# Patch embedding, attention and routed experts on one core: sixth patch product's inputs, two split expert products, late routing and the block finish rearranged

## What was changed

In the patch stage the sixth group is transposed into banks 6 and 7 instead of 2 and 3, and copied out by VectorE; the first product is cut in two around the fourth transpose; VectorE's and GpSimd's steps there are in another order. The masks of the first scores are written ahead of the first projection, and the V projection of image 0 stands behind the scores. Among the first four expert blocks, blocks 2 and 3 use the split product; late routing is asked for between the two halves of block 1's hidden layer; and a block's finish takes weight x b2 + residual first and weight x product behind it, where it was product + b2 and then weight x that + residual. Left out of the diff below: the new semaphores, a helper that names the product's bank (`4 + t % 2`, as before), and the place of the class rows' DMA, now behind the first tile's.

```diff
RING = 4
+    WHOLE = 2
     PIECES = 3
...
+        def patch_bank(w):
...
+            return 6 if w == G - 1 else 2 * (w % 2)
...
             pool.wait_ge(ld_z, Z_LOADS)
-            add_ln2_b(0)
-            tile_rstd(0)
-            add_ln2_b(1)
-            add_ln2_b(2)
-            for t in range(1, TILES - 2):
+            pool.wait_ge(px_norm, G)
+            for u in range(WP):
+                add_ln2_b(u)
+            for t in range(TILES - 2):
                 tile_rstd(t)
...
             load_block(3)
-            pool.wait_ge(to_row_done, 1)
-            store_block(0)
             for par in range(2):
...
             load_block(RING)
+            pool.wait_ge(to_row_done, 1)
+            store_block(0)
             for k in range(1, NBLK):
...
             def patch_evict(w):
-                par = w % 2
+                first = patch_bank(w)
                 act.wait_ge(px_T, w + 1)
                 for c in range(PC):
-                    src = bank[2 * par + c // 3][:, (c % 3) * R:(c % 3 + 1) * R]
+                    src = bank[first + c // 3][:, (c % 3) * R:(c % 3 + 1) * R]
                     ins = act.activation(pxT[:, c, w // 2, :, w % 2, :].rearrange("p a (h b) -> p a h b", h=G),
...
-            for w in range(G):
+            for w in range(G - 1):
                 patch_evict(w)
...
             copy_k(0, 1)
+            copy_xnT(1, 1)
             copy_v(0, 0)
-            copy_xnT(1, 1)
...
                 if split:
-                    act.wait_ge(y_ps, k)
+                    if not early(k, WHOLE + 1):
+                        act.wait_ge(y_ps, k)
                     upper_w2(k, e)
...
+            copy_x2T(B - 1)
             expert(0, 0, split=False)
-            copy_x2T(B - 1)
             expert(1, 1, split=False)
             exp_logits(1, FIRST, B)
-            expert(2, 0, split=False)
-            expert(3, 1, split=False)
-            act.wait_ge(blk_ex_done, 2)
             for e in range(X):
                 act.wait_ge(ld_w2[e], 16)
+            expert(2, 0)
+            expert(3, 1)
+            act.wait_ge(blk_ex_done, 2)
             with act.Fori(EARLY // 2, NBLK // 2 - 1) as i:
...
             def patch_T(w):
-                par = w % 2
+                first = patch_bank(w)
                 pe.wait_ge(px_norm, w + 1)
-                if w >= 2:
+                if 2 <= w < G - 1:
                     pe.wait_ge(px_Tcopied, w - 1)
                 for c in range(PC):
-                    ins = pe.transpose(bank[2 * par + c // 3][:, (c % 3) * R:(c % 3 + 1) * R],
+                    ins = pe.transpose(bank[first + c // 3][:, (c % 3) * R:(c % 3 + 1) * R],
                                        pxn[:, w % 4, c * 128:(c + 1) * 128], ident[0:R, 0:R])
...
-            def patch_mm(t):
+            def patch_mm(t, passes=range(PC)):
                 a, u = t // WP, t % WP
-                pe.wait_ge(px_Tcopied, 2 * u + 2)
+                pe.wait_ge(px_Tcopied, min(2 * u + 2, G - 1))
+                if u == WP - 1:
+                    pe.wait_ge(last_Tcopied, 1)
                 if t >= 2:
                     pe.wait_ge(pz_biased, t - 1)
-                for c in range(PC):
+                for c in passes:
                     ins = pe.matmul(bank[4 + t % 2][0:R, 0:E],
                                     pxT[:, c, u, a, :, :].rearrange("p v r -> p (v r)"), w_patch_sb[:, c, :],
                                     start=(c == 0), stop=(c == PC - 1))
-                ins.then_inc(pz_ps, 1)
+                if c == PC - 1:
+                    ins.then_inc(pz_ps, 1)
...
             ins.then_inc(pg_ps, 1)
-            keep_awake(24)
+            keep_awake(21)
             patch_T(0)
...
             patch_T(2)
-            keep_awake(4)
+            keep_awake(2)
             pe.wait_ge(ld_patch, PATCH_LOADS)
-            patch_mm(0)
+            patch_mm(0, range(0, PC // 2))
             patch_T(3)
+            patch_mm(0, range(PC // 2, PC))
             patch_T(4)
+            pe.wait_ge(pg_ready, 1)
             patch_T(5)
...
             patch_mm(2)
-            pe.wait_ge(pg_ready, 1)
             weight_T(0)
...
             norm_T(0, 0)
-            pe.wait_ge(px_Tcopied, G)
+            for g in range(NG):
+                if g >= 2:
+                    pe.wait_ge(pz_biased, TILES - NG + 1 + g)
+                mask(g)
             project_qk(0, 0)
-            project_v(0, 0)
             norm_T(1, 1)
-            pe.wait_ge(pz_biased, TILES)
-            for g in range(NG):
-                mask(g)
             pe.wait_ge(v_ones, 1)
...
                                 ins.then_inc(scores_ps, 1)
+                if early(s, 1):
+                    pe.wait_ge(xnT_copied, 2)
+                    project_v(0, 0)
                 if r is not None:
...
-            def down(k, par):
-                pe.wait_ge(act_split, k - EARLY + 1)
-                pe.wait_ge(y_biased, k - 1)
-                for c in range(FC):
+            def down(k, par, halves=range(2)):
+                if halves[0] == 0:
+                    pe.wait_ge(act_split, k - WHOLE + 1)
+                    pe.wait_ge(blk_done, k - 1)
+                for c in range(halves[0] * FC // 2, (halves[-1] + 1) * FC // 2):
                     if c % (FC // 2) == 0:
-                        pe.wait_ge(w2_split, 2 * (k - EARLY) + c // (FC // 2) + 1)
+                        pe.wait_ge(w2_split, 2 * (k - WHOLE) + c // (FC // 2) + 1)
                     for n, (a, w) in enumerate(((act_up, w2_up), (act_up, w2_low), (act_low, w2_up))):
...
                                         start=(c == 0 and n == 0), stop=(c == FC - 1 and n == 2))
-                ins.then_inc(y_ps, 1)
+                if c == FC - 1:
+                    ins.then_inc(y_ps, 1)
...
                 if half == 0 and not early(k, 2):
-                    pe.wait_ge(y_biased, k - 1)
+                    pe.wait_ge(blk_done, k - 1)
                 pe.wait_ge(gelu_done, 2 * k + half + 1)
...
             block_T(1, 1)
-            hidden(0, 0)
+            hidden(0, 0, [0])
             normed_T(B - 1, (B - 1) % 2)
+            hidden(0, 0, [1])
+            find_logits(B - 1)
             pe.wait_ge(weights_tagged, 1)
...
             hidden(1, 1, [0])
-            find_logits(B - 1)
+            late_ranks()
+            block_T(2, 2)
             hidden(1, 1, [1])
-            block_T(2, 2)
             pe.wait_ge(blk_ex_done, 1)
...
             down_whole(0, 0, e, 0)
-            late_ranks()
             down_whole(0, 0, e, 1)
+            pe.wait_ge(tokens_tagged, 2)
+            tell(OX[:, TELLS:TELLS + 2 * LATE], tagged2, B, 0, 2).then_inc(tokens_ps, 1)
             hidden(2, 2)
...
             down_whole(1, 1, e, 0)
-            pe.wait_ge(tokens_tagged, 2)
-            tell(OX[:, TELLS:TELLS + 2 * LATE], tagged2, B, 0, 2).then_inc(tokens_ps, 1)
             down_whole(1, 1, e, 1)
             hidden(3, 3)
-            e = whole_expert(2)
-            down_whole(2, 0, e, 0)
+            down(2, 0, [0])
             block_T(4, 0)
-            down_whole(2, 0, e, 1)
+            down(2, 0, [1])
             hidden(4, 0)
...
             block_T(5, 1)
-            e = whole_expert(3)
-            down_whole(3, 1, e, 0)
-            down_whole(3, 1, e, 1)
+            down(3, 1)
             with pe.Fori(1, (NBLK - 2) // RING) as i:
...
+            def last_evict():
+                w = G - 1
+                first = patch_bank(w)
+                dve.wait_ge(px_T, w + 1)
+                for c in range(PC):
+                    src = bank[first + c // 3][:, (c % 3) * R:(c % 3 + 1) * R]
+                    ins = dve.tensor_scalar(pxT[:, c, w // 2, :, w % 2, :].rearrange("p a (h b) -> p a h b", h=G),
+                                            src.rearrange("p (a b h) -> p a h b", a=2, h=G),
+                                            pg[:, c // 2, 0, c % 2:c % 2 + 1], pg[:, c // 2, 1, c % 2:c % 2 + 1],
+                                            ALU.mult, ALU.add)
+                ins.then_inc(last_Tcopied, 1)
...
             def tile_stats(t):
...
                 dve.wait_ge(pz_ps, t + 1)
                 dve.wait_ge(pz_biased, t + 1)
...
             tile_stats(0)
+            last_evict()
+            dve.wait_ge(ld_z, Z_LOADS)
             tile_rows(0)
+            tile_stats(1)
             dve.wait_ge(ld_cls, 32)
...
                .then_inc(cls_done, 1)
-            for t in range(1, TILES - 2):
-                tile_stats(t)
-                tile_rows(t)
+            tile_stats(2)
+            tile_rows(1)
+            tile_rows(2)
+            tile_stats(3)
+            tile_rows(3)
...
             ln1_norm(1)
+            ln1_statistics(2, LN1_GROUPS[2], LN1_PLACES[2])
             tile_rows(TILES - 2)
-            ln1_statistics(2, LN1_GROUPS[2], LN1_PLACES[2])
             tile_stats(TILES - 1)
...
                 dve.wait_ge(gelu_done, 2 * k + 2)
-                dve.wait_ge(y_ps, k)
```

(72 more changed lines are left out.)

## What the kernel has to compute

```python
# tokens: 16 images, patches of 16 x 16 x 3 = 768 values
z = layernorm(patches, ln1_g, ln1_b)
z = einsum('bnp,pe->bne', z, W_proj) + b_proj
z = layernorm(z, ln2_g, ln2_b)
z = concatenate([cls, z], axis=1) + pos_emb
h = concatenate([z, txt], axis=1)                 # (16, 114, 256)

# attention: 16 heads of 16, causal
q, k, v = split(layernorm(h) @ w_attn.T)
h = h + softmax(mask(q @ k.T * 16 ** -0.5)) @ v @ w_proj.T

# experts: top 1 of 8, hidden layer of 1024
x = layernorm(h).reshape(-1, 256)
probs = softmax(x @ gate_w)
e, weight = argmax(probs), max(probs)
h = h + weight * (gelu(x @ w1[e] + b1[e]) @ w2[e] + b2[e])
```

## Baseline

| what | value |
|---|---|
| median of 3 runs | 374.13 us (373.35 to 374.80) |
| profiled execution, its own time | 374.77 us |
| its span in the profile | 372.6 us |
| PE busy | 340.5 us, 91% |
| DVE busy | 280.1 us, 75% |
| ACT busy | 208.1 us, 56% |
| POOL busy | 110.6 us, 30% |
| granted TensorE clock, 46 to 190 us | 1.00 |
| the same, 200 to 210 us and 210 to 220 us | 0.67 and 0.83 |
| split of an activation block, upper part (L1591), mean | 695 ns |
| split of half a w2 block, lower part (L1599), mean | 1218 ns |

### Its profile

How to read it: one execution, slowest core, us unless ns; L and a number is a source line. 1 busy time by engine, 2 the same in 40 slices (tenths; PEclk the granted TensorE clock), 3 DMA queues, 4 the chain that set the end, 5 groups by cost and what they waited for, 6 DMA issues and landing times.

```text
span 372.6 us, 9667 instructions
## 1 busy us (share of the span) xinstructions
PE 340.5 (91%) x3302; PEld 301.3 (81%) x3302; DVE 280.1 (75%) x570; ACT 208.1 (56%) x502; POOL 110.6 (30%) x192
## 2 busy tenths in 40 slices
PE   4979989999999999999975899999999999999991
PEld 2657677888888888888853799999999999999991
DVE  1866679998998999888997347356877877878860
ACT  1481366777666666666662253354755656656540
POOL 5542522222222222231003302404324325234221
PEclk9999999999999999999996699999999999999998
DMA  7471079910000000000006577847556557463000
GB/s 190 148 244 45 22 229 350 341 57 26 25 23 24 25 25 25 25 25 27 27 28 256 186 289 270 289 142 257 187 162 249 202 183 266 158 235 110 29 2 0
DMA packets 24349, 50.33 MB, mean 135 GB/s; under 512 B 2130, under 2 KB 14587, under 8 KB 24195
## 3 DMA queue, kind: packets, MB, share of 16 engines
q1 hardware_dynamic: 20699, 41.56, 33.4%
q0 software_dynamic: 2816, 7.64, 6.2%
q10 hardware_dynamic: 808, 0.79, 0.7%
HBM read 43.78 MB, written 6.62 MB: 135 GB/s over the span
## 4 chain that ended last, share of the span: by engine, by line
PE 75%; DVE 7%; ACT 5%; DMA 5%; issue 4%; POOL 1%; DVEq 1%; POOLq 0%; ACTq 0%
PE bank L1077 16%; PE bank L1089 11%; PE bank L895 7%; PE bank L967 6%; DMA rows_room<-token_rows,from_row 5%; PE bank L1102 5%; PE bank L990 4%; PE bank L1041 4%; PE bank L834 4%; PE bank L901 3%; PE bank L1048 3%; PE bank L1006 3%; ACT experts L635 3%; PE bank L815 2%; ACT w_ring L726 2%
## 5 line engine op out<-in xcount | busy, mean ns | idle before, releaser
L1077 PE MATMUL bank<-blkT,w_ring 128*128 128x128 f32 x704 | 84.8, 280 | 0.0
L1077 PEld LDWEIGHTS bank<-blkT,w_ring 128*128 128x128 f32 x704 | 83.3, 197 | 0.2
L782 ACT ACTIVATE rows_room<-bank,b1T 128x128 f32<-128x128 f32 x176 | 49.7, 366 | 28.9 <-PE bank L1077 28.9
L772 ACT ACTIVATE w_up<-experts 128x1024 fp32r x34 | 34.1, 1050 | 36.7 <-PE bank L1089 33.4
L732 ACT ACTIVATE w_ring<-w_ring 114x456 f32<-114x456 f32 x64 | 36.3, 582 | 27.7 <-DVE w_ring L1462 27.6
L565 POOL DMA_INDIRECT rows_room<-token_rows,from_row x22 | 22.9, 1042 | 77.8 <-DVE blk_out L1612 71.7
L1455 DVE TENSOR_REDUCE smax<-bank 114x4 f32<-114x456 f32 x64 | 38.7, 626 | 4.1 <-PE bank L990 3.5
L507 POOL TENSOR_TENSOR rs<-mv,eps 114x1 f32<-114x1 f32 (+1 forms) x31 | 5.9, 190 | 115.1 <-DVE mv L1538 96.3
L1599 DVE TENSOR_TENSOR w_low<-experts,w_up 128x1024 fp32r<-128x1024 f32 x34 | 40.0, 1218 | 0.0
L1089 PE MATMUL bank<-w_up,act_up 128*128 128x256 f32 x136 | 39.9, 293 | 0.0
L573 POOL DMA_INDIRECT out_dram<-blk_out,to_row x22 | 28.8, 1311 | 37.1 <-DVE blk_out L1612 31.9
(11 more groups left out here) (179 smaller groups left out, 625.2 us busy)
## 6 DMA issues: line engine op xcount, KB each, us to landing
w_ring<-in_L_ffn_w_dram SPq DMA_DIRECT2D x22, 1024.0 KB, 5.0
experts<-in_L_ffn_w_dram SPq DMA_DIRECT2D x8, 1024.0 KB, 12.0
token_rows<-work SPq DMA_DIRECT2D x16, 228.0 KB
experts<-in_x_dram SPq DMA_DIRECT2D x3, 576.0 KB, 6.8
rows_room<-in_txt_dram SPq DMA_DIRECT2D x1, 1232.0 KB
attn_w<-in_L_ffn_b_dram SPq DMA_DIRECT2D x1, 1024.0 KB, 8.7
experts<-in_L_tok_W_proj_dram ACTq DMA_DIRECT2D x2, 384.0 KB, 5.7
experts<-in_L_attn_w_attn_dram SPq DMA_DIRECT2D x1, 768.0 KB, 4.5
```

The costliest lines, as they stand in the source:

```text
L772: act.activation(w2_up[:, part, :], w2_sb[:, bass.ds(e, 1), part, :], ACT.Copy)\
L782: ins = act.activation(actT[:, par, c, :], bank[2 * par + c // 4][:, c % 4 * 128:(c % 4 + 1) * 128], ACT.Gelu, bias=b1T[:, bass.ds(e * FC ...
L1077: ins = pe.matmul(bank[2 * par + n][:, j * 128:(j + 1) * 128], w1_now[:, slot, c, f * 128:(f + 1) * 128], blkT[:, par, c, :], start=(c == ...
```

## A guess before measuring

TensorE was taken to bound both changed stretches, save where another engine holds it. The terms summed as 374.1 - 1.7 + 1.1 - 0.4 = 373.1 us, put slightly lower at 372.9 us, range 371.2 to 374.7 us.

## Timing with the edit

Change in run time: -0.48%.

| what | before | changed |
|---|---|---|
| median, first comparison (9 runs each) | 374.18 us | 372.39 us (371.49 to 374.40) |
| ratio, 95% interval | | 0.9952 (0.9934 to 0.9970) |
| the same kernel again, in a later comparison (18 and 8 runs) | 374.79 us | 372.84 us, ratio 0.9936 (0.9911 to 0.9961) |
| profiled execution, its own time | 374.77 us | 371.49 us |
| its span | 372.6 us | 369.7 us |

The change makes the kernel 1.8 us faster (2.0 us in the second comparison, by the medians).

The account below looks back on a forecast made before the run.

Parts of the forecast that it names:

- The patch stage: Up to the first scores: TensorE's waits of 1.73 and 0.49 us go, 2.0 us; 1.7 us kept after moved masks and V projection.
- The split products of blocks 2 and 3: First expert blocks: a whole product takes 3.7 us, a split one 3.0 us; two of them save 1.4 us.
- The wait ahead of block 3's product: Expert blocks: VectorE has 7.2 us of work against TensorE's 5.4 us, so block 3's split product starts some 2 us late.
- The late tell's wait: Ahead of expert block 2: the second tell of late routing waits about 0.5 us for its VectorE chain.
- The experts as a whole: First expert blocks, savings and new waits together: 1.1 us longer.
- The loop of later blocks: Steady loop of expert blocks: the finish has two steps as before, so nothing changes.
- The end: After the last product: one finish step of 0.42 us is gone, counted as 0.4 us.

Follow-up runs that it names:

- patch half: Kernel before with only the patch-stage and first-scores edits (including moved masks and V projection), experts as before: 373.68 us against 374.75, ratio 0.9976.
- expert half: Kernel before with only the expert edits (split products in blocks 2 and 3, late routing moved forward, new finish order), patch stage as before: 375.01 us, ratio 1.0014.

## Review

### Why the prediction was right, and where its terms were off

The main cause of the 1.8 to 2.0 us is the patch stage. TensorE's waits for the copies of the patch groups, 1.73 and 0.49 us, fell to 0.21 us, the first scores of attention started at 43.5 us instead of 45.3, and attention handed this on to its end, 1.9 us earlier in the profiled pair (197.86 us, before 199.80). With the patch half of the change alone the kernel measured 0.9976 of the time before (0.9958 to 0.9994); with the expert half alone 1.0014 (0.9998 to 1.0030), where a loss of 1.0 us ahead of block 5, a gain of 0.5 us at the end and a smaller one in the loop of later blocks cancel, as told below. The forecast sum was a gain of 1.7 us in the patch stage and a loss of 0.7 us in all behind it, 373.1 us, put at 372.9; measured were 372.4 and 372.8 us.

The patch stage. The forecast had 2.0 us less waiting and kept 1.7 of them after the moved masks and V projection. The mechanism is right, the 1.7 us is in part luck. From the first patch product to the transposes of the first image it is 20.0 us in all six traces with the new patch stage and 22.2 us in both with the old one: 2.1 us less, as forecast. But the masks, moved ahead of the first projection, held it: the fourth waited 1.39 us for VectorE's bias of the sixth product. From those transposes to the first scores it is 5.7 us instead of 4.8, so the reorder cost 1.0 us and not 0.3. With masks and V projection put back the first scores started at 42.6 us, another 0.95 us earlier, and attention ended 0.8 us earlier. What is left in every trace is 1.2 us. The rest is a term that the forecast did not have, an earlier start of the first product: 17.6 to 18.1 us in six traces with the new patch stage, 18.1 and 18.4 us in the two with the old one, 0.6 us in the profiled pair and 0.4 us on the mean. It differs by 0.3 us between two executions of the changed kernel, and no run shows that the fewer filling matmuls ahead of it bring it.

The split products of blocks 2 and 3. Forecast was 0.7 us each, from 3.7 us of busy time against 3.0 us from start to start. From its start to the next hidden layer block 3's plain product took 3.55 us and its split one 2.94: 0.6 us. The stretch with block 2's product became 0.8 us shorter (7.47 to 6.66 us from hidden layer to hidden layer); beside the changed kernel with plain products in blocks 2 and 3 (7.25 us) it is 0.6 us too. "FP8 and Floating Point Precision" of the Trainium skill, section "TensorE Precision Notes", says that a true fp32 product takes four passes through the array; three products of reduced fp32 in its place took a sixth less here, 2.94 us instead of 3.55.

The wait ahead of block 3's product. Forecast was 2 us, from VectorE doing the copy of block 4 first and then 7.2 us of other work, the 2.5 us weights chain among it; measured was 1.89 us. With that chain moved ahead of the copy, into time that VectorE idled, the wait was gone and 2.0 us with it (9.22 to 7.19 us), ratio 0.9926. The late tell's wait, forecast at 0.5 us, was 0.56 us.

The experts as a whole were forecast 1.1 us longer, and so they are, though the profiled pair hides it: from the first tell behind attention to block 5's hidden layer the kernel before took 46.3 us, the changed one 45.9 us in one execution and 47.6 us in another. What hides it is how long TensorE had half clock. From block 0's hidden layer on this can be taken off: TensorE is busy throughout the next 6 us, and behind them the granted clock is 1.00, so 6 us x (1 - the granted clock of these 6 us) is an estimate of what was lost. Before, block 0's hidden layer to block 5's took 37.63 us, the clock of its first 6 us was 0.59, and 35.2 us are left. With the patch half alone 35.3 us are left, its 0.52 us wait for block 4's gather taken off too. The four traces with the expert half as the change has it (the changed kernel twice, the expert half alone, and the kernel with masks and V projection put back) have 36.2 to 36.3 us: 1.0 us more. The parts give the same: waits of 0.56 and 1.89 us, less 0.8 us for block 2 and 0.6 us for block 3. With the weights chain moved ahead of the copy it is 34.3 us.

The loop of later blocks. It was forecast to stay as it was. From block 5's hidden layer to the last it is 108.8 us before; the five executions with split products in blocks 2 and 3 have 108.4 to 108.7, two others with plain ones 109.2 and 109.4. This 0.1 to 0.5 us is a term that the forecast did not have. What causes it was not isolated; the PE timeline shows waits of 0.2 to 0.6 us for gathers there in all of them.

The end. One step of 0.4 us less was forecast behind the last product. From the last hidden layer to the end of VectorE's last step it is 11.2 us in both traces with the old finish and 10.7 us in all six with the new one: 0.5 us less. What follows, the last scatter, takes 6.5 to 6.8 us with either.

What stays open: the two halves alone give 0.9976 x 1.0014 = 0.9990, the whole gives 0.9952 and 0.9936. The gap is 1.4 to 2.0 us by these ratios and 1.0 to 1.1 us by the medians. Part of it is the clock: over 105 runs, fitted with one level for each kernel, a mean granted clock higher by 0.001 went with a span shorter by 0.14 us, and the changed kernel's runs had 0.978 on the mean, the expert half's 0.975, the kernel before's 0.976 to 0.977. With that taken out, a gap of about 1 us is left: by this fit the patch half takes 1.7 us off the span where the experts have their new order, and 0.7 us where they have the old one, with standard errors of 0.2 us. The patch half alone thus accounts for a part of the gain only, and no run here shows why it brings less on the old order. The low-clock stretch at the head of the experts and late gathers move between executions, and no run ties either to the combination.

### What to carry to other kernels

Where one engine works in order and another waits for it, look for its idle time just ahead of the step that the other needs late: here 2.5 us of work stood behind a copy that VectorE had waited 1.9 us for, and moving it ahead took the whole wait away. A group written early, such as the masks here, holds all that stands behind it on its engine until its own last input is there; count that wait before moving it forward. Replacing a product by a cheaper one that needs splits pays only if the engines that split are free in that stretch, and two changes that cancel are seen only when each is run by itself.

### What the runs showed of the hardware that was not expected

At the end of attention TensorE idled 3.3 to 3.7 us, and its granted clock fell from 1.00 to 0.50 (2.4 to 1.2 GHz) at a time that differed: from 1.0 us before this idle time began to 1.5 us after. In some executions it came back for a few microseconds and fell again, in others it stayed low until 210 or 212 us, with TensorE at work from 197 or 198 us on. Over 190 to 216 us its mean was 0.80, 0.74 or 0.67 in all eight traces, 0.80 and 0.67 for the same kernel. From the first tell to block 2's hidden layer the changed kernel took 22.7 us at 0.80 and 24.4 us at 0.67. A single profile pair is therefore uncertain by 1.6 us in this kernel, nearly as much as the change itself brings. A stretch that lies outside it is far steadier: from the first scores to the first tell behind attention it was 154.3 to 154.5 us in all eight traces.
